# Masks of the last ten slots spread over TensorE, VectorE and ScalarE, and the last sums moved in a masked-attention kernel

**Profiler page.** How to read it: one execution, slowest core, us unless ns; L and a number is a source line. 1 busy time by engine, 2 the same in 40 slices (tenths; PEclk the granted TensorE clock), 3 DMA queues, 4 the chain that set the end, 5 groups by cost and what they waited for, 6 DMA issues and landing times.

```text
span 669.5 us, 13160 instructions
## 1 busy us (share of the span) xinstructions
PE 643.9 (96%) x3799; PEld 373.0 (56%) x3799; DVE 523.2 (78%) x1448; ACT 572.7 (86%) x1080; POOL 555.1 (83%) x532
## 2 busy tenths in 40 slices
PE   8987999999999999999999999999999999999798
PEld 8653655555555555555555555656565555545354
DVE  4977878888797888878788887888888778778522
ACT  4468999999898999989999998989999898989652
POOL 5227998989988898998989899998989899687982
PEclk9999999999999999999999999999999999999999
DMA  7541643646534364552536464353545434244502
GB/s 228 126 96 54 157 106 98 158 112 163 123 90 117 92 163 112 152 131 88 131 91 158 111 171 116 92 129 84 158 112 143 112 104 96 75 127 111 143 18 79
DMA packets 61062, 79.12 MB, mean 118 GB/s; under 512 B 9152, under 2 KB 35904, under 8 KB 60992
## 3 DMA queue, kind: packets, MB, share of 16 engines
q1 hardware_dynamic: 60992, 78.29, 45.2%
HBM read 19.01 MB, written 8.39 MB: 41 GB/s over the span
## 4 chain that ended last, share of the span: by engine, by line
PE 81%; ACT 6%; issue 4%; DVE 3%; POOL 2%; DMA 2%; SPq 1%; ACTq 0%; POOLq 0%
PE ps_attn L519 17%; PE ps_prob L573 15%; PE ps_job L630 9%; PE ps_max L495 8%; PE ps_job L647 7%; PE ps_prob L569 6%; PE ps_job L640 6%; PE ps_max L573 4%; PE ps_max L532 4%; ACT probsT L879 3%; PE ps_max L602 2%; DVE masked_out L725 2%; DMA stacks<-parts 2%; POOL sums L432 2%; PE ps_job L461 1%
## 5 line engine op out<-in xcount | busy, mean ns | idle before, releaser
L725 DVE CUSTOM_DVE_ANT_0 masked_out<-ps_max,mask 128x512 f32<-128x512 f32 x512 | 323.5, 683 | 26.9 <-PE ps_max L495 26.8
L432 POOL TENSOR_TENSOR sums<-sums,probsT 128x512 f32<-128x512 f32 x248 | 310.3, 1295 | 0.5 <-ACT probsT L879 0.4
L879 ACT ACTIVATE probsT<-ps_prob 128x512 f32<-128x512 f32 x384 | 225.5, 592 | 35.3 <-PE ps_prob L573 29.2
L432 POOL TENSOR_TENSOR sums<-probsT 128x512 f32<-128x512 f32 x128 | 160.8, 1290 | 79.5 <-ACT probsT L879 79.5
L573 PE MATMUL ps_prob<-stacks 98*128 98x512 f32 x384 | 170.3, 444 | 3.6 <-ACT ps_prob L892 3.5
L519 PE MATMUL ps_attn<-probsT,v_sb 128*32 128x512 f32 x1024 | 136.5, 605 | 0.9 <-DVE attnT L792 0.9
L573 PEld LDWEIGHTS ps_prob<-stacks 98*128 98x128 f32 x384 | 72.1, 188 | 114.8 <-ACT ps_prob L892 77.3
L892 ACT ACTIVATE ps_prob<-maskT 128x512 f32<-128x512 f32 x213 | 127.7, 599 | 2.9
L879 ACT ACTIVATE probsT<-ps_max 128x512 f32<-128x512 f32 x128 | 76.4, 597 | 6.2 <-PE ps_max L573 0.9
L892 ACT ACTIVATE ps_max<-maskT 128x512 f32<-128x512 f32 x122 | 72.2, 592 | 7.8 <-DVE row_max L725 7.8
L495 PE MATMUL ps_max<-parts 32*128 32x512 f32 x512 | 68.6, 493 | 10.2 <-ACT probsT L879 7.3
(11 more groups left out here) (118 smaller groups left out, 917.5 us busy)
## 6 DMA issues: line engine op xcount, KB each, us to landing
stacks<-parts SPq DMA_DIRECT2D x384, 128.0 KB, 2.4
y<-in_x_dram SPq DMA_DIRECT2D x16, 512.0 KB, 4.0
out_dram<-y SPq DMA_DIRECT2D x32, 256.0 KB, 2.5
x_in<-in_x_dram SPq DMA_DIRECT2D x15, 512.0 KB, 3.9
adj_raw<-in_adj_dram SPq DMA_DIRECT2D x1, 1024.0 KB, 7.8
stacks<-max_rows SPq DMA_DIRECT2D x64, 8.0 KB, 1.8
x_in<-in_x_dram SPq DMA_DIRECT2D x4, 128.0 KB, 2.1
wq_raw<-in_L_gnn_Wq_dram SPq DMA_DIRECT2D x1, 256.0 KB, 3.8
```

The source lines that it names most:

```text
L432: pool.tensor_tensor(sums[g][:, j, :], first, probsT[k][:, j, :], ALU.add).then_inc(added, 1)
L725: dve.tensor_tensor_reduce(masked_out[i % 2][:, :], ps_max[j][:, :], mask[:, t, :], 1.0, -3e38, ALU.add, ALU.max, row_max[n % DT][:, j, t: ...
L879: act.activation(probsT[k][:, j, :], bank_of(q)[:, :], ACT.Exp).then_inc(probs_ready, 1)
```

**Timings so far.**

| what | value |
|---|---|
| time, median of three (lowest, highest) | 672.34 us (670.99, 672.62) |
| the profiled execution's own time | 671.27 us |
| its span | 669.5 us |
| TensorE products busy | 643.9 us, 96% |
| ScalarE busy | 572.7 us, 86% |
| GpSimd busy | 555.1 us, 83% |
| VectorE busy | 523.2 us, 78% |

**Computes.**

```python
h = jnp.maximum(_layernorm(x, axis=-1), 0.0)
q = (h @ Wq + bq).reshape(b, n, H, HD)          # k and v alike
scores = jnp.einsum('bqhd,bkhd->bhqk', q, k) / jnp.sqrt(jnp.float32(HD))
scores = scores + (1.0 - adj)[None, None, :, :] * -1000000000.0
attn = jax.nn.softmax(scores, axis=-1)
out = jnp.einsum('bhqk,bkhd->bqhd', attn, v).reshape(b, n, d)
return x + out @ Wo + bo
```

**Modification.**

`LIGHT_SLOT` is 118. In slots 118 to 121 the masks of tiles 1 and 3 are all put there by TensorE (before: five of these eight). In slots 122 to 127 TensorE put in all four masks of a slot; now it puts in that of tile 0, VectorE those of tiles 1 and 3, and ScalarE that of tile 2. `add_last(2)` moves from slot 128 to slot 127, and `add_last(3)` from behind the units of slot 128 to before `attend(128)`. VectorE's new writes stand before and behind `take_out` at the head of each slot, so ahead of `turn_sums`.

```diff
--- before.py
+++ after.py
@@ -49,6 +49,7 @@
     SCALAR_SOON = (1, 4, 5, 6)
     SCALAR_FOURTH = (1, 5)
     SCALAR_SECOND = (1, 4, 5, 6)
+    LIGHT_SLOT = SLOTS * (B - 1) - 2
     WARM_UP = 68
     KEEP_WARM = 10
     STEPS = 8
@@ -163,6 +164,7 @@
         max_rows_ready = sem("max_rows_ready")
         max_stacked = [sem(f"max_stacked{g}") for g in range(DT)]
         seeded = sem("seeded")
+        seeded_dve = sem("seeded_dve")
         scores_done = sem("scores_done")
         probs_ready = sem("probs_ready")
         added = sem("added")
@@ -225,12 +227,18 @@
         def by_matrix(q):
 
             s, j = divmod(q, G)
-            return ((j == 1 and s % SLOTS not in SCALAR_SECOND) or (j == 3 and s % SLOTS not in SCALAR_FOURTH) or q < 2
-                    or s >= SLOTS * B - MAX_AHEAD)
+            if s >= LIGHT_SLOT:
+
+                return j in (1, 3) if s < SLOTS * B - MAX_AHEAD else j == 0
+            return ((j == 1 and s % SLOTS not in SCALAR_SECOND) or (j == 3 and s % SLOTS not in SCALAR_FOURTH) or q < 2)
+
+        def by_vector(q):
+
+            return not by_matrix(q) and q // G >= SLOTS * B - MAX_AHEAD and q % G in (1, 3)
 
         def seeds(q):
 
-            return sum(not by_matrix(i) for i in range(q + 1))
+            return sum(not by_matrix(i) and by_vector(i) == by_vector(q) for i in range(q + 1))
 
         def group_summed(s):
 
@@ -568,7 +576,7 @@
                         pe.wait_ge(max_rows_ready, 1)
                     pe.matmul(dst[:, :], mask_diag[:, :], maskT[:, k, :], start=True, stop=False)
                 else:
-                    wait(pe, seeded, seeds(q))
+                    wait(pe, seeded_dve if by_vector(q) else seeded, seeds(q))
 
                 pe.matmul(dst[:, :], stacks[g][:KROWS, 1, j, k * P:(k + 1) * P], stacks[g][:KROWS, 0, j, :],
                           start=False, stop=True, skip_group_check=not by_matrix(q)).then_inc(scores_done, 1)
@@ -680,10 +688,13 @@
 
             for s in range(FIRST_SLOT, LAST_SLOT):
                 quad(s)
+                if s == LAST_SLOT - 2:
+                    add_last(3)
                 attend(s)
                 add_up(s)
                 if s == LAST_SLOT - 3:
                     add_last(1)
+                    add_last(2)
                 unit(s, 0)
                 job(s, 0)
                 unit(s, 1)
@@ -703,9 +714,6 @@
                     value_bias()
                 if s in (-2, -1):
                     keep_warm()
-                if s == LAST_SLOT - 2:
-                    add_last(2)
-                    add_last(3)
             for g in range(DT):
                 last_output(g)
 
@@ -733,6 +741,15 @@
                 wait(dve, max_hi_ready, n + 1)
                 dve.tensor_tensor(rows[:, 1, :], turned_bank(n)[:TT * G, :P], rows[:, 0, :].bitcast(fp32),
                                   ALU.subtract).then_inc(max_rows_ready, 1)
+
+            def seed(s, j):
+
+                q = s * G + j
+                if not 0 <= q < GROUPS * TT * G or not by_vector(q):
+                    return
+                wait(dve, probs_ready, bank_user(q) + 1)
+                dve.tensor_scalar(bank_of(q)[:, :], maskT[:, q // G % TT, :].bitcast(fp32), MASK_SCALE, None,
+                                  ALU.mult).then_inc(seeded_dve, 1)
 
             def low_part(s):
 
@@ -829,7 +846,9 @@
             dve.tensor_scalar(b_col["q"][:, :], b_col["q"][:, :], SCALE, None, ALU.mult).then_inc(bias_ready, 1)
 
             for s in range(FIRST_SLOT, LAST_SLOT):
+                seed(s, 1)
                 take_out(s)
+                seed(s, 3)
                 if s == BIAS_SLOT + 1:
                     dve.wait_ge(c_done, 1)
                     dve.wait_ge(loaded["bo"], 16)
@@ -881,7 +900,7 @@
             def seed(s, j):
 
                 q = s * G + j
-                if not 0 <= q < GROUPS * TT * G or by_matrix(q):
+                if not 0 <= q < GROUPS * TT * G or by_matrix(q) or by_vector(q):
                     return
                 k = q // G % TT
                 if q < 4:
```

**After the run.** Run time stayed within half a per cent, up by 0.46%.

The changed kernel takes 675.65 us (median of six executions, 673.66 to 676.16) against 672.0 us (670.99 to 673.49) for the kernel before: ratio 1.0046, 95% interval 1.0026 to 1.0066. It is slower by about 3 us. In a second series of executions the same kernel gave 674.84 against 672.22 us, ratio 1.0034 (1.0016 to 1.0052).

A forecast was written before the change was run, and what follows sets the result against it. From slot 122 on TensorE was taken as the chain, with slot 125's sums waiting for GpSimd. Savings of 0.5 and 2.2 us against new waits left it 0.7 us slower, rounded to 0.6: 672.9 us, range 670.6 to 674.9.

The forecast's parts named there:

- the gain in slots 122 to 124 does not reach the end: Slots 122 to 124: about 4.5 us of mask products saved ends as TensorE idle time, since slot 125's sums wait for GpSimd.
- 0.5 us of the gain: Slots 122 to 124: the part kept, 0.5 us, because attend(125) is done before the sums of slot 125 are ready.
- VectorE's write holds up the turning of the sums in slot 125: Slot 125: VectorE's tile 3 write, needing tile 0's exponential, delays the turning from 648.39 to about 650.4 us.
- The wait of attend(126): Behind slot 125's sums: attend(126), ready near 650.7 us, loses 1.5 us until the scaling ends near 652.1 us.
- From there to the last sums: Slot 127: ScalarE's tile 2 write comes behind tile 0's exponential; add_last(3) waits for the last exponential, near 661.7 us.
- From the last sums to the end of the last scaling: Kernel's end: two attends of 0.9 us and a 0.69 us scaling follow the sums; last scaling ends near 665.1 us.
- Sum: 0.7 us slower: Whole kernel: last scaling ends near 665.1 us against 664.4 before, 0.7 us slower, rounded to 0.6.
- the granted clock might fall in the new idle time: TensorE's new idle time: its granted clock may fall there, the main way to "slower", chance 0.24; no size given.

**Why the prediction was wrong.**

Below, "the stretch" runs from the end of GpSimd's last add of group 30 to the first addition of the output. The kernel before is compared with a second profile of the changed kernel in which TensorE's granted clock stayed at 1.00 over the whole stretch.

```profile
650.17 0.69 DVE L792 TENSOR_TENSOR attnT<-ps_attn,inv_sum 128x512 f32<-128x512 f32 x1
...
665.20 0.42 DVE L762 TENSOR_TENSOR y<-ps_job,y 128x256 f32<-128x256 f32 x1 [0.79 <-PE ps_job L669]
```

These are from the kernel before, and the next two from the second profile of the changed kernel, whose last add ended at 647.18 us.

```profile
665.60 0.69 DVE L809 TENSOR_TENSOR attnT<-ps_attn,inv_sum 128x512 f32<-128x512 f32 x1
...
667.85 0.42 DVE L779 TENSOR_TENSOR y<-ps_job,y 128x256 f32<-128x256 f32 x1 [1.56 <-PE ps_job L677]
```

**The main cause.** The time went to waits between engines in the last three score slots, 125 to 127, where TensorE had been the chain. With TensorE putting in all four masks again in these three slots alone, and all else as changed, the kernel takes 672.63 us, ratio 0.9995 (0.9977 to 1.0013) to the kernel before, while the changed kernel beside it takes 674.84 us, ratio 1.0034 (1.0016 to 1.0052). In profiles with the clock at 1.00 the stretch is 18.4 us before, 20.7 us changed and 18.8 us with these masks put back. So the nine products of 0.23 us that were saved there cost 1.9 us in waits beyond what they saved. A mask needs the exponential that frees its bank, whatever engine puts it in; TensorE's own product then takes 0.23 us, and a write of VectorE or ScalarE 0.6 to 0.7 us, while TensorE waits, and VectorE's also holds up the turning of the sums behind it. Most of the other 0.5 us is the moved sums' (below). Ahead of the stretch the changed kernel's second profile is another 0.34 us later, which no run explains.

**That the gain in slots 122 to 124 does not reach the end: right.** The forecast let TensorE wait there for GpSimd's adds and kept 0.5 us of the gain. The sums of slot 125 began 0.62 us behind the last add before and 0.05 us behind it in the changed kernel's first profile, 0.57 us kept; the last add itself ended 0.42 us later. The reason was told too simply, though. TensorE came to these sums at about 647.1 us, only 0.24 us ahead of GpSimd, since it had already waited for exponentials and masks (1.04 us for VectorE's mask of tile 3 in slot 124): from 634 to 646 us it was busy for 9.7 us of 12, and for all 12 us in the kernel before, where 4 of them also ran at a granted clock of 0.57. Without GpSimd's adds TensorE would have come to the sums 0.4 us sooner than before in these profiles, almost as little.

**That VectorE's write holds up the turning of the sums in slot 125: right, its size partly by luck.** The wait of attend(126) was put at 1.5 us and was 1.40 us. With this one mask put in by TensorE the wait is gone and the stretch 1.2 us shorter. The turning began at 650.31 us (650.4 forecast). But the forecast let the scaling end near 652.1 us, and that is when it began: it ended at 652.78 us. The kernel before has 2.47 us from the start of the turning (648.39 us) to the end of the scaling (650.17 + 0.69 us), which added to 650.4 gives 652.9 us. The wait came out nearly right because TensorE was ready for attend(126) at 651.5 us and not at 650.7 us.

**The step that failed: "Sum: 0.7 us slower".** The mechanism was right and its size was not; with the clock held the stretch is 2.3 us longer. Each term is counted from GpSimd's last add. attend(126) was put 5.3 us behind it and began 5.6 us behind it, through the scaling above. From there to the last sums the forecast had 9.6 us, and the waits in slots 126 and 127 made it 9.9. From the last sums to the end of the last scaling it had 3.4 us, and that took 3.6. Together the last scaling began 18.4 us behind the last add against 16.9 us before, 1.5 us more and not 0.7. The largest term was left out: the sum ended at the last scaling. Behind it stand the output products, and four of them, 1.9 us on TensorE, do not need this scaling. Before, they ran while VectorE turned and inverted the sums, because only one attend stood ahead of them. With the last sums ahead of both attends, the four products start only when the scaling does, and the first output is added 2.25 us after the scaling begins instead of 1.48 us: 0.77 us more.

**That the granted clock might fall in the new idle time: it did in one profile, under the closing products, and cost 1.7 us there.** It was named as the way to "slower", with a chance of 0.24, and not put in the time. How much of the 3 us of the medians is due to it is not settled: only one execution of each series has a trace, filling the last two waits with idle products left the median where it was (ratio 1.0042), and at the same mean clock the changed kernel is still 3.0 us slower or more.

**What each half does.** With the last sums moved and the masks as before, the kernel takes as long as before (ratio 1.0000). The last scaling comes 0.4 us sooner in the stretch and the output 0.8 us later behind it, 0.3 us in all. With the masks changed and the sums in their old place the ratio is 0.9996, though the stretch is 1.4 us longer; five of those ten executions had a mean granted clock of 1.000, against one in 31 of the kernel before, and at a mean of 0.997 they took 674.32 us (four) against 671.76 us (ten). So this median does not show that the masks alone are free. Together the stretch is 2.3 us longer, more than the 1.7 us of both; that attend(128) no longer fills the wait for the last exponential would explain it, by the chains. Why executions with only the masks changed keep their clock more often, and those with both do not, stays open.

**What to carry to other kernels.**

Taking work from the engine that sets the time pays only if the engine that does it instead is done before the product that needs it. At the end of a kernel, where no later stage fills the gaps, a 0.23 us product on TensorE was cheaper than a 0.6 to 0.7 us write on another engine, for which TensorE had to wait. When a step is moved ahead of others, follow the chain to the last store: what used to hide behind it may now stand in line, as the output products did. And look first for waits on another engine that no saving moves: work saved ahead of such a wait is worth at most the time by which the engine came late to it, 0.6 us here.

**What the hardware showed.**

The executions of one kernel on one core differ in the mean of TensorE's granted clock, and a lower mean goes with a longer time: for the kernel before, the median is 671.78 us at a mean clock of 0.997, 673.01 us at 0.994 to 0.995 and 675.19 us at 0.992 (eleven, seven and four executions). Where a fall lies matters. In the profile of the kernel before one fall, 0.57 over 634 to 638 us, came behind TensorE's idle time at 631 to 634 us and cost 0.6 us at most, since GpSimd's last add ended at 646.84 us and the sums began at 647.46 us; in the changed kernel's first profile one fall under the closing products cost 1.7 us.

VectorE's write of a 128 x 512 float32 mask from SBUF into PSUM took 0.68 to 0.70 us, and ScalarE's 0.60 us. The Trainium skill, VectorE: DVE Perf Modes, section "Why PSUM operands drop a tier", says that a PSUM operand holds float32 at one element a cycle. It argues from what is read, and here PSUM is only written; the 0.69 us fits it all the same, since it is as long as the 0.69 us of a product of two tensors, one of them in PSUM.
